# Masked query copies divided 6 + 2, the maxima's DMAs ahead of expert loads and stacking, casts moved

### What is the reference?

```python
w_bot = einsum('bg,got->bot', cond, weight * mask)
h = einsum('bnt,bot->bno', x, w_bot) + bias
Q, K, V = rope(split(h @ Wq)), rope(split(h @ Wk)), split(h @ Wv)     # 16 heads of 8
scores = einsum('bhqd,bhkd->bhqk', Q, K) / sqrt(8)
attn = softmax(where(causal, scores, -inf))
x = x + merge(attn @ V) @ Wo
y = sum_over_2_experts(w_e * (gelu(x @ g_e) * (x @ u_e)) @ d_e) + shared_mlp(x)
x = x + quantized(y) @ quantized(weight).T * scales + bias            # 127 levels
```

### What does the change do?

ScalarE makes six masked copies of the queries and VectorE the other two, in one operation with broadcast operands. One of the stacking transfers of batch 0 moves from ScalarE's queue to SyncE's. SyncE issues the first half's maxima ahead of the two expert loads, and the second half's ahead of batch 1's stacking. TensorE's value product of batch 2 goes behind the transpose of the second half's maxima. VectorE's cast of the identity goes behind routing and the rotary products. In batch 1 the transpose of the quantized weight goes behind that of the quantized activations, which no longer waits for it.

```diff
--- before.py
+++ after.py
@@ -45,7 +45,7 @@
 
 K_PARTS = (0, 0, 1, 1, 0, 2)
 Q_PARTS = (0, 1, 0, 1, 2, 0)
-SP_BLOCKS, ACT_BLOCKS = ((0, 1, 4), (0, 1, 2, 3, 4, 5)), (2, 3, 5)
+SP_BLOCKS, ACT_BLOCKS = ((0, 1, 2, 4), (0, 1, 2, 3, 4, 5)), (3, 5)
 FILLS = 4 + 8
 DMAS = len(K_PARTS)
 ONES_BF = float(np.array(0x3F803F80, np.uint32).view(np.float32))
@@ -59,7 +59,7 @@
 
 FIRST_ORDER = (4, 5, 0, 6, 7, 1, 2, 3, 8, 9, 10, 11)
 OPENED = 4
-ACT_MASKED = 4
+ACT_MASKED = 6
 EARLY = 7
 HELD = 4
 EARLY_AT = (H - 1, H + 1, H + 2, H + 4)
@@ -284,8 +284,9 @@
 
             for h in range(3, H + PV_LAG + 2):
                 if b == 0 and h == HALF:
-                    yield "projections", AHEAD
+                    yield "features", AHEAD
                     yield "maxima", 1
+                    yield "values", AHEAD
                 if h < H:
                     yield "score", h
                 if b == 0 and h in (3, 4, 5):
@@ -296,10 +297,10 @@
                     yield "pv", (h - PV_LAG) // GROUP
                 if h >= PV_LAG + 5 and (h - PV_LAG - 5) % 4 == 0:
                     yield "otr", (h - PV_LAG - 5) // 4
-                if b == 1 and h == 5:
-                    yield "wq", 0
                 if b > 0 and h == 7:
                     yield "qtr", 0
+                if b == 1 and h == 8:
+                    yield "wq", 0
                 if b > 0 and h == 11:
                     yield "ffn", 0
                 if b < B - 1 and h in EARLY_AT:
@@ -374,13 +375,13 @@
             sp.dma_start(shared_sb[:], shared).then_inc(ld["shared"], 16)
             stack(0)
             sp.wait_ge(stacked[0], 16 * DMAS)
+            stack_maxima(0, 0)
             sp.wait_ge(topi_ready, 1)
             load_expert(0, 0)
             load_expert(0, 1)
             sp.dma_start(fb_sb[:], fbias).then_inc(ld["fb"], 16)
-            stack_maxima(0, 0)
+            stack_maxima(0, 1)
             stack(1)
-            stack_maxima(0, 1)
             load_expert(1, 0)
             stack(2)
             stack_maxima(1, 0)
@@ -474,7 +475,7 @@
                 pool.wait_ge(parts_ready, 3 * (b + 1))
 
             weight_of(1)
-            pool.wait_ge(dve_masked, HALF - ACT_MASKED)
+            pool.wait_ge(dve_masked, 1)
             weight_products(AHEAD, link)
             pool.wait_ge(nparts_ready, 1)
             weight_sum(AHEAD, link)
@@ -902,17 +903,18 @@
             dve.wait_ge(ld["y"], 16)
             dve.wait_ge(ld["cw"], 16)
             first_conditioned_weight()
-            dve.wait_ge(ld["ident"], 16)
-            nc.vector.tensor_copy(ident_bf[:], ident[:]).then_inc(identbf_ready, 1)
             routing()
             rotary_cos(0)
             rotary_swapped(0)
+            dve.wait_ge(ld["ident"], 16)
+            nc.vector.tensor_copy(ident_bf[:], ident[:]).then_inc(identbf_ready, 1)
             dve.wait_ge(roped_ready, 1)
             split(nc.vector, 0, link)
             dve.wait_ge(ld["head"], 16)
-            for h in range(ACT_MASKED, HALF):
-                nc.vector.tensor_scalar(probs[:, h, 0:S], roped[:, 0, 0, 0], head_sb[:, h:h + 1], None, ALU.mult)\
-                    .then_inc(dve_masked, 1)
+            last = [128, HALF - ACT_MASKED, S]
+            nc.vector.tensor_tensor(probs[:, ACT_MASKED:HALF, 0:S], roped[:, 0, 0, 0].unsqueeze(1).to_broadcast(last),
+                                    head_sb[:, ACT_MASKED:HALF].unsqueeze(2).to_broadcast(last), ALU.mult)\
+                .then_inc(dve_masked, 1)
             for g in range(len(groups(0))):
                 for f in range(FILLS // 2 * g, FILLS // 2 * (g + 1)):
                     row_max(0, f)
@@ -951,7 +953,7 @@
                     last_output()
                     break
                 for what, i in phase2(b):
-                    if what == "projections":
+                    if what == "features":
                         rotary_cos(AHEAD)
                     elif what == "wq":
                         quantized_weight_out()
@@ -982,7 +984,7 @@
                     pe.wait_ge(act_ready, UNITS * (b - AHEAD) - HELD - 1)
                 pe.matmul(HID[:, 0:S], wbT[:], xT_sb[:, tokens(b)], start=True, stop=True).then_inc(cond_done, 1)
 
-            def projections(b):
+            def features(b):
                 pe.wait_ge(ld["aw"], 16)
                 pe.wait_ge(hT_ready, b + 1)
                 if b == AHEAD:
@@ -997,6 +999,8 @@
                     for q in range(2):
                         ins = pe.matmul(SWAPPED[b][:, q * S:(q + 1) * S], sw[:, q, :], hT[:], start=True, stop=True)
                     ins.then_inc(swapped_done, 1)
+
+            def values(b):
                 if b > AHEAD:
                     pe.wait_ge(act_ready, UNITS * (b - AHEAD) - HELD + 1)
                 for t in range(QT):
@@ -1004,10 +1008,15 @@
                                     start=True, stop=True)
                 ins.then_inc(val_done, 1)
 
+            def projections(b):
+                features(b)
+                values(b)
+
             def quantized_weight():
 
                 pe.wait_ge(identbf_ready, 1)
                 pe.wait_ge(wqbf_ready, 1)
+                pe.wait_ge(qT_ready, 1)
                 pe.transpose(WQT, wq_bf[:], ident_bf[:])
                 pe.matmul(WSCALE, ones[:], wdiag[:], start=True, stop=True).then_inc(wscale_done, 1)
 
@@ -1081,10 +1090,9 @@
                 if f >= OPENED:
                     pe.wait_ge(fill_read, f - 3)
                     mask_bank(0, f)
-                if first + heads <= ACT_MASKED:
-                    pe.wait_ge(act_masked, first + heads)
-                else:
-                    pe.wait_ge(dve_masked, first + heads - ACT_MASKED)
+                pe.wait_ge(act_masked, min(first + heads, ACT_MASKED))
+                if first + heads > ACT_MASKED:
+                    pe.wait_ge(dve_masked, 1)
                 dst = fill_bank(0, f)[:].rearrange("p (h k) -> p h k", h=heads)
                 for i in range(heads):
                     ins = pe.matmul(dst[:, i, :], probs[:, first + i, 128 * t:128 * t + 128],
@@ -1215,8 +1223,6 @@
 
             def q_transpose(b):
                 pe.wait_ge(q_ready, b + 1)
-                if b == 0:
-                    pe.wait_ge(wqT_ready, 1)
                 for t in range(QT):
                     ins = pe.transpose(QTR[:, 128 * t:128 * t + 128], q_bf[:, t], ident_bf[:])
                 ins.then_inc(qtr_done, 1)
@@ -1301,8 +1307,10 @@
                 for what, i in phase2(b):
                     if what == "score":
                         score(b, i)
-                    elif what == "projections":
-                        projections(i)
+                    elif what == "features":
+                        features(i)
+                    elif what == "values":
+                        values(i)
                     elif what == "condition":
                         condition(i)
                     elif what == "wq":
```

### What does the profiler show before the change?

One profiled execution on the slowest core, in us unless ns is written; L12 is line 12 of the kernel. 1 busy time (PEld: TensorE's weight loads), 2 busy tenths in 40 slices (PEclk: granted clock), 3 DMA queues, 4 the chain that ended last, 5 costly groups with the idle time before them and its releaser, 6 DMA issues.

```text
span 163.8 us, 3784 instructions
## 1 busy us (share of the span) xinstructions
PE 146.5 (89%) x1301; PEld 121.1 (74%) x1303; DVE 119.0 (73%) x465; ACT 81.7 (50%) x169; POOL 61.8 (38%) x53
## 2 busy tenths in 40 slices
PE   7999995888889989989799999988999998999951
PEld 7998774665569969755479996755999774789940
DVE  6899995574799958868899738679994565434373
ACT  0764327457542228855622388754236977432300
POOL 8360739395499995284500031032000500500000
PEclk9999999999999999999999999999999999999996
DMA  5891518431000452504300505010041311000001
GB/s 147 272 328 44 152 47 328 118 90 31 0 4 0 158 170 65 196 8 115 108 0 2 192 10 194 8 30 0 6 138 60 125 72 32 0 4 0 0 2 32
DMA packets 10874, 13.46 MB, mean 82 GB/s; under 512 B 1215, under 2 KB 8935, under 8 KB 10855
## 3 DMA queue, kind: packets, MB, share of 16 engines
q1 hardware_dynamic: 8767, 11.45, 21.9%
q10 hardware_dynamic: 2088, 1.77, 3.4%
HBM read 9.46 MB, written 0.52 MB: 61 GB/s over the span
## 4 chain that ended last, share of the span: by engine, by line
PE 59%; DVE 17%; DMA 11%; SPq 3%; issue 3%; ACT 3%; ACTq 1%; POOL 1%; DVEq 0%; POOLq 0%
PE bank L1029 21%; PE bank L1065 13%; PE bank L1175 6%; DMA operands<-first_nmT 4%; PE bank L1149 4%; PE bank L1115 4%; DMA ident<-in_identity 4%; DMA operands<-parts 3%; PE bank L1191 3%; PE bank L1155 3%; DVE negated L757 2%; PE bank L1157 1%; PE bank L1210 1%; ACTq L323 1%; DVE x_hi L804 1%
## 5 line engine op out<-in xcount | busy, mean ns | idle before, releaser
L463 POOL TENSOR_TENSOR w_lo<-expert,w_hi 128x1024 fp32r<-128x1024 f32 x8 | 18.8, 2355 | 60.3 <-ACT w_hi L563 60.3
L524 ACT ACTIVATE gact<-bank 128x256 f32<-128x256 f32 x48 | 18.5, 385 | 35.9 <-PE bank L1029 33.9
L542 ACT ACTIVATE probs<-bank 128x384 f32<-128x384 f32 x64 | 28.3, 494 | 11.3 <-PE bank L1157 11.0
L1029 PE MATMUL bank<-x_hi,w_hi 128*128 128x256 f32 x96 | 31.3, 327 | 1.0 <-ACT gact L524 0.4
L757 DVE CUSTOM_DVE_ANT_0 negated<-bank,wide_sb 128x128 bf16<-128x128 f32 (+1 forms) x96 | 28.6, 354 | 0.0
L1029 PE MATMUL bank<-x_lo,w_hi 128*128 128x256 f32 x96 | 26.9, 287 | 0.2
L1029 PE MATMUL bank<-x_hi,w_lo 128*128 128x256 f32 x96 | 26.9, 282 | 0.0
L1149 PE MATMUL bank<-mask_sb,ident_bf 128*128 128x256 bf16 x64 | 17.7, 276 | 3.5 <-DMA operands<-first_nmT 2.9
L1029 PEld LDWEIGHTS bank<-x_hi,w_hi 128*128 128x128 f32 x96 | 18.2, 190 | 2.9 <-DVE x_hi L804 1.4
L1065 PE MATMUL bank<-expert,act_ 128*128 128x128 f32 x128 | 19.6, 276 | 0.4 <-DVE act_ L742 0.4
L742 DVE SCALAR_TENSOR_TENSOR act_<-bank,gate_w,gact 128x256 f32<-128x256 f32 x32 | 15.5, 483 | 5.9 <-ACT gact L524 5.6
(11 more groups left out here) (150 smaller groups left out, 278.9 us busy)
## 6 DMA issues: line engine op xcount, KB each, us to landing
expert<-in_experts SPq DMA_DIRECT2D x8, 768.0 KB, 4.5
operands<-parts SPq DMA_DIRECT2D x21, 128.0 KB
shared_sb<-in_shared SPq DMA_DIRECT2D x1, 768.0 KB, 4.4
xT_sb<-in_xT ACTq DMA_DIRECT2D x1, 384.0 KB, 7.2
operands<-parts ACTq DMA_DIRECT2D x3, 128.0 KB
out<-res SPq DMA_DIRECT2D x3, 128.0 KB, 2.9
cw_sb<-in_cw ACTq DMA_DIRECT2D x1, 256.0 KB, 3.8
cw_sb<-in_cw SPq DMA_DIRECT2D x1, 256.0 KB, 3.5
```

The lines of the kernel that those rows point to most:

```text
L463: nc.gpsimd.tensor_tensor(w_lo[:, k], w[:, 0:2 * I], w_hi[:, k].bitcast(F32), ALU.subtract)\
L524: nc.scalar.activation(gact[:, u % 2], GATE[:, 0:S], ACT.Gelu_apprx_tanh).then_inc(gelu_ready, 1)
L542: nc.scalar.activation(probs[:, h % PSLOTS], st_bank(b, h)[:, 0:384], ACT.Exp, scale=ISQ).then_inc(exp_ready, 1)
L1029: return pe.matmul(dst[:, 0:S], w[:, k, col:col + 128], x[:], start=start, stop=stop)
```

### How long did it take before?

| | |
|---|---|
| device time, median of 3 | 165.53 us |
| the profiled execution | 165.6 us, span 163.8 us |
| busy: PE, DVE, ACT, POOL | 89%, 73%, 50%, 38% |
| granted TensorE clock, mean | 0.99 |
| PE waits for `operands<-first_nmT` | 2.9 us in 2 waits |
| PE waits at the query transpose for the copied scale (L1221 <- L709) | 0.8 us, once |
| DVE's four masked copies (L914) | 15.89 to 18.06 us; PEld waits 0.15 us for them |
| ACT's four masked copies (L589) | 13.23 to 14.94 us |
| DVE's cast of the identity (L906) | at 8.43 us, 1.34 us long |
| first half's maxima transposed (L1126) | at 23.07 us |

### What did the forecast say?

TensorE was taken to bound the kernel nearly throughout, so only its waits and what feeds them count. Gains of 1.5 us by batch 1's fills and 0.4 in batch 1, about 1.9 of 165.5, gave 163.6 us, range 162.0 to 165.1.

### What happened to the run time?

About level: a run takes 0.49% more time than it did.

The changed kernel takes 166.55 us, the median of 20 runs (165.65 to 168.4); the kernel before takes 165.62 us over as many. The ratio is 1.0049, 95% interval 1.0026 to 1.0072: half a per cent slower. The ratios leave out the executions that took over 1.5% longer than the fastest of their kernel, so they differ a little from the quotients of the medians. The profiled execution of the changed kernel took 165.72 us, near its fastest, with a span of 163.9 us against 163.8; so the traces show where time went and came back, and only a tenth of a microsecond of the difference in the end.

The account below looks back on a forecast made before the run.

Parts of the forecast that it names:

- The two waits for the maxima of batch 0's heads go: Batch 0, TensorE: waits of 2.34 us for the first half's maxima and 0.58 us for the second half's go.
- VectorE's cast, moved off its early chain, gives 0.4 us, and the masked copies little: Batch 0: the split begins earlier, perhaps 0.4 us; TensorE had waited only 0.15 us for VectorE at the masked copies.
- The second maxima are copied at 31.4, the stacking is first issued at 32.6, TensorE wants it at 37.2 to 37.5: Batch 0 times in us: second maxima copied 31.4, their DMA issued 31.8, batch 1's first stacking 32.6, wanted 37.2 to 37.5.
- The stacking lands near 38.9, and TensorE gets a new wait of 1.5 us: Before batch 1's fills: six 128 KB blocks at 154 GB/s need about 5 us; the wait takes back half of 3.3 us.
- The transpose that no longer waits for the weight's scale gives 0.4 us in batch 1: Batch 1: the 0.8 us wait goes, but the next transpose still needs VectorE's copy; 0.4 us counted.
- The sums themselves: 3.3 us won before batch 1's fills, about half taken back; 1.5 + 0.4, about 1.9 us of 165.5: 163.6 us.
- the way to a slower kernel: Second maxima copied no earlier than 34: stacking lands near 41.1, batch 1 starts 0.6 us later, 166.1 us in all.

### Why was the prediction wrong?

**The main cause.** The change takes 3.3 us of waits and work out of batch 0 and gives all of it back at one place: TensorE waits 3.21 us there for batch 1's six stacking transfers, because their order in SyncE's queue puts them last. Its clock then falls to 1.2 GHz for some 3 us, which costs another 0.7 us. With two orders of that queue mended, the stacking ahead of the second maxima and the expert loads issued at 18.5 us instead of 25.7, the same kernel took 163.01 us, 0.9844 of the kernel before. Neither is enough alone: with the stacking's place alone mended it took 166.59 us (ratio 1.0004), with the loads' alone 166.59 us too (1.0026), and in both traces TensorE waited 3 us or more and its clock fell.

- **The two waits for the maxima of batch 0's heads go.** Right. 2.34 and 0.58 us were counted, and both went. The first half's maxima were issued at 23.50 (23.4 was forecast), and score 4, which had waited for them, started at 26.42 instead of 29.26.
- **VectorE's cast, moved off its early chain, gives 0.4 us, and the masked copies little.** Right in size: batch 0's first product on the stacked operands starts at 23.18 instead of 23.51, 0.33 us earlier.
- **The second maxima are copied at 31.4, the stacking is first issued at 32.6, TensorE wants it at 37.2 to 37.5.** Right: 30.97, 32.32 and 37.2.
- **The stacking lands near 38.9, and TensorE gets a new wait of 1.5 us.** Mechanism right, size wrong, and this is the first step that failed. It landed at 40.17 and the wait was 3.21 us. The rate was as assumed: 142 to 164 GB/s in each microsecond from 34 to 38, and 138 in the next. The two ends were not. From the first issue at 32.32 the data took until about 34 to flow in full, 1.7 us or more where 1.35 were counted, and from the end of the data near 39 to the landing another 1.1 us passed, for which the sum had nothing: "data moved" was taken for "landed". The data itself ended about where the sum had it, since the first issue came 0.3 us sooner than forecast; from the landing to TensorE's first product it took 0.25 us more. The Trainium skill, "DMA: Bandwidth & Descriptors", section "Anatomy of one DMA — SWDGE (gpsimd) path", says that a transfer's semaphore can't fire before the last byte is confirmed landed, and puts most of a fixed 2 us there, for transfers issued by GpSimd; the 1.1 us here, for transfers issued by SyncE, point the same way.
- **The clock.** It wasn't in the sum at all: the second step that failed. After a wait of 3.21 us the granted clock went from 1.00 to 0.50 at about 41.4 us, and the way from batch 1's first fill to batch 0's residual sum, where its expert layer starts, took 5.75 us instead of 5.05. With 26 idle products put into the wait the clock stayed at 1.00, the same way took 4.89 us, and the ratio was 0.999 (0.9958 to 1.0022) instead of 1.0049. The Trainium skill, "TensorE: Matmul & The Clock Gate", section "What's actually happening", gives the same two levels, 1.2 and 2.4 GHz, and ties the lower to an idle engine; the trace agrees, with a granted clock of 1.00 or 0.50 and a fall about a microsecond behind the wait.
- **The transpose that no longer waits for the weight's scale gives 0.4 us in batch 1.** Right: a wait of 0.79 us became one of 0.27 us for VectorE's copy, and from one residual sum to the next it took 35.42 us and takes 34.90.
- **The sums themselves.** Two are loose. A wait of 1.5 us out of 3.3 us won leaves 1.8 us at batch 1's fills, and a landing at 38.9 leaves 1.6; the forecast took 1.5. For the way to a slower kernel, second maxima copied at 34 us would by the same steps land the stacking at 41.5 and not at 41.1, and the 0.4 us of batch 1 were left out; the two slips cancel in its 166.1 us. Neither moved the forecast by more than 0.3 us.

Put together: forecast 1.5 + 0.4 us won; measured in the profiled executions 0.07 us won at batch 1's fills, 0.70 lost to the clock, 0.52 won in batch 1, a balance of 0.1 us lost. The medians differ by 0.9 us, so most executions lose more than the profiled one. What they lose beyond it was not traced. The low clock is a likely part: in the variant with only the expert loads moved up it lasted from 39.6 to beyond 46 us, and the way from the first fill to the residual sum took 6.59 us. Of the changed kernel's 20 executions the six with the lowest mean clock (0.971 to 0.977) took 166.55 to 168.4 us, and the one with the highest (0.994) took 165.66. The 13 in between, 0.98 to 0.987, took anything from 165.65 to 166.94, so the mean clock doesn't order them all.

The strongest way to a slower kernel was seen in the right place, a late stacking, but tied to the wrong event. It was said to need second maxima copied no earlier than 34 us; they were copied at 30.97 and the stacking landed too late all the same.

One thing stayed hidden behind the first. The prediction asked what the maxima gain by going ahead of the expert loads, and not what the loads' delay does. They moved from 22.78 to 25.66 us. With the stacking put back ahead of the second maxima, the expert data ran until about 32 us, the stacking's until 37, and the second maxima, issued at 33.88, were used at 37.76: the wait had only changed its name, 3.00 us instead of 3.21. From there to the residual sum it took 8.68 us, with the clock at 0.50 for some 3 us of them, against 7.28 us with the loads moved up as well, where the wait was 1.55 us and the clock held. The Trainium skill, "DMA: Bandwidth & Descriptors", section "Queues, rings and completion order", says that each DMA engine consumes the descriptors of a ring in order; the order in which bandwidth changes from 308 to 155 GB/s agrees with that.

### What carries over to other kernels?

Moving a small urgent transfer forward in a queue moves everything else back: list what stands behind it, with bytes and the time of its next use, and count a transfer from its issue to the landing that a wait shows (4.45 us here for the last of six), not to the end of its data. When a stage is shortened, look for the next transfer that was in its shadow; here three orders of one queue (the change as it is, with only the stacking put back, with only the expert loads moved up) moved the same 3 us of waiting from one line to another. And a wait of TensorE that becomes longer than those of the kernel before has to be priced with the clock at which the engine may run after it: 0.7 to 2.6 us here.

### What did the runs show of the hardware?

- The clock fell around waits of 3.21, 3.00, 2.81, 3.42 and 3.32 us in five traces (the changed kernel; with the stacking alone put back; the kernel before with only the first maxima moved ahead, and with only the second; the changed kernel with only the expert loads moved up), and stayed at 1.00 around one of 2.34 us in the kernel before and one of 1.55 us with both orders mended. In the last three of the five it fell before the wait was over; in the first two TensorE had been at work again for 1.0 and 1.3 us.
- What a fall cost by batch 0's residual sum: 0.7 us in the changed kernel (0.9 us against the variant kept busy through the wait) and 1.4 us with the stacking put back, where the clock was low for some 3 us; 2.6 us and 1.5 us with only the first or only the second maxima moved, where it was low for nearly 7 us.
- The cast of the identity (128x128) took 1.34 us where it stood, beside GpSimd's product of 7.79 to 9.69 us, and ended at 9.77; moved to 11.73, with GpSimd idle, it takes 0.22 us.
- Stacking transfers of 128 KB, from on-chip memory to on-chip memory, flowed at 142 to 164 GB/s in the changed kernel, expert loads of 768 KB at over 300 (308 GB/s from 30 to 32 us with the stacking put back), from one queue.
